# Attention block in fp32 on one core: value matmuls moved ahead of the fourth score/maximum pair of a step

**Profiler page.** One profiled execution on the slowest core, in us unless ns is written; L12 is line 12 of the kernel. 1 busy time (PEld: TensorE's weight loads), 2 busy tenths in 40 slices (PEclk: granted clock), 3 DMA queues, 4 the chain that ended last, 5 costly groups with the idle time before them and its releaser, 6 DMA issues.

```text
span 856.3 us, 13199 instructions
## 1 busy us (share of the span) xinstructions
PE 772.7 (90%) x4912; PEld 231.0 (27%) x4914; DVE 701.9 (82%) x878; ACT 606.6 (71%) x1173; POOL 146.4 (17%) x163
## 2 busy tenths in 40 slices
PE   8797989979999999999999999999999999999876
PEld 4231222212222322322232223232222223222323
DVE  7486987969889998899889988999889988998202
ACT  3122767857877788778877787778877887778761
POOL 3052042700202020202002100202020200220021
PEclk9796989989999999999999999999999999999999
DMA  3860256240122200001222000002222000000000
GB/s 132 198 138 1 55 120 134 59 109 18 28 36 64 41 3 2 1 27 41 40 40 64 2 2 2 27 2 40 40 52 52 2 2 2 28 2 2 2 26 12
DMA packets 26111, 35.26 MB, mean 41 GB/s; under 512 B 5376, under 2 KB 14336, under 8 KB 26048
## 3 DMA queue, kind: packets, MB, share of 16 engines
q1 hardware_dynamic: 26048, 34.42, 18.2%
HBM read 18.94 MB, written 15.47 MB: 40 GB/s over the span
## 4 chain that ended last, share of the span: by engine, by line
PE 66%; DVE 11%; ACT 11%; issue 6%; SPq 2%; DMA 1%; POOL 1%; ACTq 0%; POOLq 0%; DVEq 0%
PE pv_bank L421 26%; PE score_bank L390 22%; ACT probs L618 10%; DVE neg_max L754 6%; PE row_bank L406 5%; PE score_bank L515 3%; PE row_bank L523 3%; PE row_bank L486 2%; SPq L877 1%; PE score_bank L441 1%; DVE stats L645 1%; PE score_bank L454 1%; PE score_bank L455 1%; DVE pre_ln L718 1%; DVE mean_var L653 1%
## 5 line engine op out<-in xcount | busy, mean ns | idle before, releaser
L754 DVE TENSOR_REDUCE neg_max<-row_bank 128x1 f32<-128x1024 f32 x512 | 610.9, 1219 | 79.5 <-PE row_bank L406 69.4
L618 ACT ACTIVATE probs<-score_bank 128x512 f32<-128x512 f32 x1024 | 541.1, 599 | 163.6 <-PE score_bank L390 163.6
L390 PE MATMUL score_bank<-q_op,k_op 54*128 54x512 bf16 x1024 | 320.8, 386 | 46.7 <-ACT probs L618 33.7
L406 PE MATMUL row_bank<-k_op,q_op 51*128 51x512 bf16 x1024 | 328.5, 390 | 14.7 <-DVE neg_max L754 9.2
L421 PE MATMUL pv_bank<-probs,v_cur 128*32 128x512 f32 x2048 | 275.3, 610 | 0.7 <-ACT probs L618 0.7
L390 PEld LDWEIGHTS score_bank<-q_op,k_op 54*128 54x128 bf16 x1024 | 73.1, 94 | 373.1 <-ACT probs L618 315.7
L406 PEld LDWEIGHTS row_bank<-k_op,q_op 51*128 51x128 bf16 x1024 | 69.5, 94 | 67.7 <-DVE neg_max L754 48.3
L774 POOL TENSOR_SCALAR rstd<-mean_var 128x4 f32<-128x4 f32 x16 | 3.7, 233 | 411.8 <-DVE mean_var L653 212.9
L421 PEld LDWEIGHTS pv_bank<-probs,v_cur 128*32 128x32 f32 x2048 | 40.4, 108 | 77.0 <-issue 60.4
L515 PE MATMUL score_bank<-x1T,wt 128*128 128x512 f32 x64 | 35.2, 639 | 0.0
L726 DVE TENSOR_TENSOR pre_ln<-row_bank,x_b 128x256 f32<-128x256 f32 x16 | 6.8, 424 | 34.1 <-PE row_bank L523 34.1
(11 more groups left out here) (96 smaller groups left out, 384.5 us busy)
## 6 DMA issues: line engine op xcount, KB each, us to landing
q_op<-stacked_q SPq DMA_DIRECT2D x32, 192.0 KB
k_op<-stacked_k SPq DMA_DIRECT2D x32, 192.0 KB
stacked_q<-q_parts SPq DMA_DIRECT2D x16, 192.0 KB, 2.8
stacked_k<-k_parts SPq DMA_DIRECT2D x16, 192.0 KB, 3.0
xT<-x_t SPq DMA_DIRECT2D x4, 512.0 KB, 5.5
stacked_q<-q_parts SPq DMA_DIRECT2D x16, 128.0 KB, 2.7
stacked_k<-k_parts SPq DMA_DIRECT2D x16, 128.0 KB, 3.0
resid_in<-x SPq DMA_DIRECT2D x8, 256.0 KB, 2.8
```

The lines of the kernel that those rows point to most:

```text
L390: nc.tensor.matmul(bank[:], k_op[rows, 2 * g + pair, c * P:(c + 1) * P], q_op[rows, 2 * g + pair, qh * HALF:(qh + 1) * HALF], start=True, ...
L406: mm = nc.tensor.matmul(half_of(bank, kh), q_op[r:r + KB, 2 * g + pair, q0:q0 + P], half_of(k_op[r:r + KB, 2 * g + pair], kh), start=True, ...
L618: nc.scalar.activation(probs[:, c % 2, hh, :], bank[:], ACT.Exp).then_inc(S["score_read"], 1)
L754: nc.vector.tensor_reduce(neg_max[:, U % 2, hh, t:t + 1], bank[:], AX_X, ALU.max, negate=True).then_inc(S["row_read"], 1)
```

**Timings so far.**

- median of three runs: 857.55 us (856.93 to 859.81)
- profiled execution, its time: 858.35 us
- its span: 856.3 us
- busy: TensorE / VectorE / ScalarE / GpSimd: 772.7 / 701.9 / 606.6 / 146.4 us
- from 400 to 600 us: TensorE / VectorE / ScalarE: 186.31 / 181.69 / 158.91 us
- granted TensorE clock, 250 to 820 us: 1.00
- VectorE maxima waiting for row matmuls (100 to 820 us): 46.4 us in 123 waits

**Reference program.**

```python
# x: (4, 1024, 128), 16 heads of 8; INTER = 512
q, k, v = split(x @ Wq.T + bq), split(x @ Wk.T + bk), split(x @ Wv.T + bv)
q_stp = q @ Wqs.T + bqs                                   # 3 numbers a head
cross_kv = cross(k @ Wks.T + bks, v @ Wvs.T + bvs)
scores = (q @ k.T + q_stp @ cross_kv.T) * temp            # 1024 x 1024 a head
x = layernorm(x + (softmax(scores) @ v) @ Wo.T + bo)
x = layernorm(x + relu(x @ W1 + b1) @ W2 + b2)
```

**Patch.** The list of half steps is shifted by one head. The first half step of a step now holds the scores of head 3 of the step before and head 0 of this one, the second those of heads 2 and 1; the value matmuls of the step before come next. The row tiles and the jobs keep their half steps. In the steps without row tiles, near the end, the order of the matmuls is the one of before, in which the value matmuls stood ahead of head 3 by a special case. The first step has three scores, and the last head's scores stand in the closing step.

```diff
-    def __init__(self, exp=None, heads=(), maxima=(), pv=None, finished=None, jobs=()):
-        self.exp, self.heads, self.maxima = exp, heads, list(maxima)
+    def __init__(self, exps=(), maxima=(), pv=None, finished=None, jobs=()):
+        self.exps, self.maxima = list(exps), list(maxima)
...
             before = U * TILES + s - 1
+            held = [divmod(before, TILES) + (LAST_HEAD,)] if before >= 0 else []
+            exps = held + [(U, s, HEAD_ORDER[0])], [(U, s, hh) for hh in HEAD_ORDER[1:3]]
             for half, jobs in enumerate((early, late)):
                 m = 2 * (U * TILES + s) + half
                 due = half and before >= 0
-                steps.append(Step((U, s), HEAD_ORDER[2 * half:2 * half + 2],
-                                  max_tiles(tiles_before(m), tiles_before(m + 1)), divmod(before, TILES) if due else None,
-                                  U - 1 if due and s == 0 else None, jobs))
+                steps.append(Step(exps[half], max_tiles(tiles_before(m), tiles_before(m + 1)),
+                                  divmod(before, TILES) if due else None, U - 1 if due and s == 0 else None, jobs))
...
-    steps = [Step(pv=(ALL_UNITS - 1, TILES - 1), finished=ALL_UNITS - 1)]
+    last = (ALL_UNITS - 1, TILES - 1)
+    steps = [Step([last + (LAST_HEAD,)], pv=last, finished=ALL_UNITS - 1)]
...
             for step in plan.steps:
                 rows = max_pass(step.maxima)
-                if step.exp:
-                    U, c = step.exp
-                    if c == 0 and step.heads[0] == HEAD_ORDER[0]:
+                for U, c, hh in step.exps:
+                    if (c, hh) == (0, HEAD_ORDER[0]):
 
                         pe.wait_ge(shift_loaded[U % 2], plan.after(f"shift{U % 2}", ("max_rows", U)))
-                    for hh in step.heads:
-                        if hh == LAST_HEAD and not step.maxima and step.pv:
-                            values(*step.pv)
-                        scores(U, c, hh)
-                        next(rows, None)
+                    scores(U, c, hh)
+                    next(rows, None)
                 for _ in rows:
                     pass
-                if step.pv and (step.maxima or not step.exp):
+                if step.pv:
                     values(*step.pv)
```

More of the change, by code:

```diff
@@ L234, in __init__ @@
         for step in steps:
-            if step.exp:
-                for hh in step.heads:
-                    self._count("score", ("exp", step.exp, hh))
+            for key in step.exps:
+                self._count("score", ("exp", key))
             for tile in step.maxima:
@@ L387, in scores @@
                 qh, g = divmod(U % UNITS, GROUPS)
-                bank = score_slot(("exp", (U, c), hh))
+                bank = score_slot(("exp", (U, c, hh)))
                 rows = slice(r, r + KS)
@@ L414, in values @@
                 g = u % GROUPS
-                pe.wait_ge(S["score_read"], plan.after("score", ("exp", (U, c), LAST_HEAD)))
+                pe.wait_ge(S["score_read"], plan.after("score", ("exp", (U, c, LAST_HEAD))))
                 if c == 0:
@@ L610, in _ @@
             for step in plan.steps:
-                if step.exp:
-                    U, c = step.exp
-                    if step.heads[0] == HEAD_ORDER[0]:
+                for U, c, hh in step.exps:
+                    if hh == HEAD_ORDER[0]:
                         wait(act, S["pv_done"], plan.upto("pv", divmod(TILES * U + c - 2, TILES)))
-                    for hh in step.heads:
-                        bank = filled(("exp", (U, c), hh))
-                        nc.scalar.activation(probs[:, c % 2, hh, :], bank[:], ACT.Exp).then_inc(S["score_read"], 1)
+                    bank = filled(("exp", (U, c, hh)))
+                    nc.scalar.activation(probs[:, c % 2, hh, :], bank[:], ACT.Exp).then_inc(S["score_read"], 1)
                 if step.finished is not None:
```

**Predicted.** It saw three engines close to balance, with Exp holding some steps and TensorE those with large jobs. Lost slots in 63 tail job steps, 14 to 28 us taken as 18, gave 875 us, range 860 to 891; chance of slower 0.78.

**Effect.** Change in run time: +2.1%.

The changed kernel takes 875.97 us (median of four runs, 874.66 to 876.97) against 857.26 us before: a ratio of 1.0211, 95% interval 1.0186 to 1.0235. It is 18.7 us slower. The profiled execution after took 875.57 us, its span is 873.5 us.

The account below looks back on a forecast made before the run.

Parts of the forecast that it names:

- Pairs that share a half of the array: Attention half steps: heads 3 and 2 share a half with the row tile behind, so two pairs of four run one after the other.
- Six slots for four where a job stands between the half steps: Steps with a job between the half steps: six slots of 0.22 us in place of four, 0.44 us lost.
- Steps held by Exp hide it: Steps where the chain waits for Exp hide the lost slots: about 143 of 256 steps.
- five slots for four in a step without a job: Steps with no job between the half steps: overlap partly re-forms, five slots of 0.22 us in place of four.
- The sum: Tail's jobs that fill TensorE: 63 steps at 0.22 to 0.44 us, 14 to 28 us in all, taken as 18 us.
- weighed waits by count and found none added: Value matmuls' new place: no wait added by count, as the fourth score behind them already needs the same Exp.
- VectorE gets its tile later: VectorE gets the first row tile 0.22 us later, while maxima are only 6% of the chain.
- The rival that waits would absorb the lost slots in job steps too: Job steps: waits for Exp or VectorE's maxima absorb the loss, near 857 us; chances: within 0.3% 0.15, faster 0.07.

**Why the prediction was right.**

**Pairs that share a half of the array: right, and the main cause.** A step, the work on one tile of 128 keys, has four pairs, each a score matmul and the row matmul (half of a row tile) behind it. Operands of even heads lie on partitions from 0, those of odd heads on partitions from 64; these are the two halves of the array here. The prediction said that two of the four pairs would fall on one half and run one after the other, at 0.22 us a slot. The proof is a square of four kernels, in which only the order of the heads makes the pairs opposite (each on both halves) or mixed (two of four on one half, as the change has them). With the value matmuls in the old place, opposite pairs take 857.8 us and mixed pairs 880.8; in the new place opposite pairs take 853.5 us and mixed pairs 876.0. The pairing costs 23.0 and 22.5 us; the place of the value matmuls costs nothing and gains 4.3 and 4.8 us, for a reason given under the sum. What made the change slow is that it moved the scores by one head and left the row tiles where they were, so the odd head 3 met an odd tile and the even head 2 an even one. In the traces, two matmuls on opposite halves start at 401.03 and 401.04 us before the change, and two on the same half at 402.26 and 402.48 after it, 0.22 us apart. The Trainium skill's page "TensorEngine Tiling (Array Packing)", section "Key Properties", states that different tiles can execute matmuls in parallel. The trace agrees, with the starts at 401.03 and 401.04 us.

**Six slots for four where a job stands between the half steps: right.** A job is other work, as a piece of the feed-forward, put at the end of a half step. The prediction had a step with one lose two slots, 0.44 us. The 27 steps with first feed-forward matmuls went from 3.13 to 3.56 us (medians), a loss of 0.43.

**Steps held by Exp hide it: right, with a wrong detail.** The prediction counted five slots for four in a step without a job. In the trace the first five matmuls behind the value group start in three slots, 402.04 to 402.48, because two scores on opposite halves start together; the sixth waits until 402.77 for a row bank that VectorE still reads, and the fourth score until 403.11 for an Exp. So waits, and not slots, set this step. These steps lost nothing.

**The sum: right as a total, in part by luck.** Forecast were 14 to 28 us in 63 steps with the tail's large jobs, taken as 18; the 60 of them that have row tiles lost 21. Steps in which VectorE's maxima held the pace lost only part: the output projection's step 0.18 us, and 0.43 once each maximum reduced half the keys. Two terms were missing: the smaller jobs and the projections, some 4 us more by the same comparison of steps, and against them a gain of 4 to 5 us. That these two nearly cancel, and that 18 was taken from the lower half of the range, is luck; it brought the forecast of 875 within 1 us of the measured 876.0. The gain is a step that the prediction got wrong: it weighed waits by count and found none added, and did not see one leave the path. ScalarE's wait for old value matmuls stood in front of the first Exp behind a value group, on the chain, and moved to the second Exp, off it. The value matmuls had ended before the score did, yet their wait made the wait for the score a queue instruction of its own, 0.06 us in front of the Exp. Some 75 plain steps (no early job, held by Exp) went from 2.45 to 2.39 us, about 4.5 us in sum. Taking that wait out of the kernel before gave 852.7 us in place of 857.7; putting it back in the changed kernel with opposite pairs gave 858.6 in place of 853.5.

**VectorE gets its tile later, but that is not the price: right.** The prediction noted that VectorE gets the first row tile 0.22 us later and added nothing for it. Waits of the maxima for row matmuls rose (46.4 us from 100 to 820 us before, 72.2 from 100 to 840 after), yet with half of each row maximum's reduction left out, so that VectorE is busy 447 us in place of 702, the two kernels are still 18.6 us apart (843.0 and 861.7).

**The rival that waits would absorb the lost slots in job steps too: wrong for most of the loss.** The prediction held it possible that waits for Exp or for VectorE's maxima hide the loss there as well. They absorbed more than half in the output projection's steps and about half in the transposes' (3.49 to 3.71 us), and none in the feed-forward's (3.13 to 3.56 and 4.21 to 4.67).

**What to carry to other kernels.**

When small matmuls are paired on the two halves of the array, the pairing is part of the order: a shift by one item in one stream and not in the other can undo it without one more instruction or wait. Check it where other work of TensorE cuts the stream into short runs: where TensorE set the pace of such a step, as with the feed-forward's jobs, the step paid in full here (0.43 us of 3.13). And look at where a wait stands that is met earlier than the wait beside it: in front of the first Exp behind the value matmuls, which is on the chain, it cost 0.06 us a step here; in front of the second it cost nothing that the times show (853.5 us with it there and the pairs opposite, 852.7 for the kernel before without it).

**What was not expected of the hardware.**

- The first two scores behind the value matmuls start together at 402.04 us, although a row matmul stands between them in program order; that one starts at 402.26. The Trainium skill's page "TensorE: Matmul & The Clock Gate", section "The mechanism", has matmuls start and end strictly in program order; by these recorded starts that does not hold between the two halves, and the measurement decides here.
- A second wait of ScalarE, on a count reached about 0.3 us before the one beside it, lengthened the idle time in front of the Exp from 0.33 to 0.39 us, and the whole kernel by some 5 us: with it the wait for the score stands in the queue as an instruction of its own.
